# Signed queries, first one-hot tables on GpSimd, and a normalisation by a power in a four-block kernel

### What does this kernel compute?

```python
I = relu(q_i @ k_i.T) weighted by idx_w          # +inf in a window of 64 tokens, -inf ahead
_, idx = top_k(I, 96)                            # keys and values per query token
key_c, value, kr_sel = (c_kv @ W_uk)[idx], (c_kv @ W_uv)[idx], (x @ W_kr)[idx]
key_r = rotate(softplus(kr_sel)); query_r = rotate(softplus(c_q @ W_qr))
scores = (query_c . key_c + query_r . key_r) * 96 ** -0.5
out = softmax(scores) @ value @ W_out            # 8 heads
x = layernorm(x + out)                           # (x - mean) / sqrt(var + 1e-5)
```

### What does the change do?

The copies that transpose the queries multiply them by the negated scale, so scores come out scaled and with their sign turned; the mask adds +1e30 instead of -1e30, a minimum takes the place of the maximum, and the exponential uses that minimum as its bias with a scale of -1. The multiplication that made the bias is gone. The first one-hot tables are compared on GpSimd, three steps ahead, in six buffers; the second ones stay on VectorE, in three buffers, with a semaphore of their own. In the attention's layernorm GpSimd raises var + 1e-5 to the power -0.5 and makes the shift; ScalarE's root and VectorE's reciprocal and shift are gone there.

```diff
-SLOTS = {"OH": 3, "Gs": 4, "Vg": 5, "P": 4, "PT": 3}
+AHEAD_OH = 3
+SLOTS = {"OH": 6, "OH2": 3, "Gs": 4, "Vg": 5, "P": 4, "PT": 3}
...
 def pe_attention(pe, s, m, bank):
...
         pe.wait_ge(s["oh"], f + 1)
+        if r >= 12:
+            pe.wait_ge(s["oh2"], 4 * b + r - 11)
...
 def act_attention(act, s, m, bank):
...
-            act.activation(dst, filled()[:, :].rearrange("p (h g t) -> p h g t", h=4, t=4), ACT.Copy).then_inc(s["prep_act"], 1)
+            act.activation(dst, filled()[:, :].rearrange("p (h g t) -> p h g t", h=4, t=4), ACT.Copy, scale=-SCALE).then_inc(s["prep_act"], 1)
         elif what == "norm":
-            act.wait_ge(s["st"], 4 * p + 4)
-            act_root(act, s, m, 4 * p)
             act_divided(act, s, m, m.X0, p, 4 * p, p)
...
-        act.activation(Pk, ..., ACT.Exp, scale=SCALE, bias=m.mx[:, k % SLOTS["P"], 1:2],
+        act.activation(Pk, ..., ACT.Exp, scale=-1.0, bias=m.mx[:, k % SLOTS["P"], 0:1],
...
 def dve_attention(v, s, m, bank, dv):
...
         elif what == "norm":
-            dve_divided(v, s, m, dv, m.X0, p, 4 * p, p)
+            v.wait_ge(s["ln_sh"], p + 1)
+            dve_divided_tile(v, s, m, m.X0, p, 4 * p)
...
     def one_hot(k):
...
-        t = v.tensor_scalar(m.OH[:, slot, :], at, c("iotap")[:, few:few + 1], None, ALU.is_equal)
-        if t0 >= 192:
-            few = 4 if t0 < 224 else 2
-            t = v.tensor_scalar(m.OH2[:, slot, :], at, c("iotap")[:, few:few + 1], None, ALU.is_equal)
-        t.then_inc(s["oh"], 1)
+        v.tensor_scalar(m.OH2[:, n % SLOTS["OH2"], :], m.BC[:, b % 2, (t0 - 64) * 32:(t0 - 64) * 32 + 512],
+                        c("iotap")[:, few:few + 1], None, ALU.is_equal).then_inc(s["oh2"], 1)
...
-                                   scale=1.0, scalar=LOW, op0=ALU.add, op1=ALU.max, accum_out=mx[:, 0:1]).then_inc(dv.up(), 1)
+                                   scale=1.0, scalar=HIGH, op0=ALU.add, op1=ALU.min, accum_out=mx[:, 0:1]).then_inc(s["mx"], 1)
         else:
-            v.tensor_reduce(mx[:, 0:1], bk[:, 0:width], AX, ALU.max).then_inc(dv.up(), 1)
-        v.wait_ge(dv.sem, dv.n)
-        v.tensor_scalar(mx[:, 1:2], mx[:, 0:1], -SCALE, None, ALU.mult).then_inc(s["mx"], 1)
+            v.tensor_reduce(mx[:, 0:1], bk[:, 0:width], AX, ALU.min).then_inc(s["mx"], 1)
...
 def pool_attention(g, s, m):
...
+        elif what == "norm":
+            lo = 4 * p
+            g.wait_ge(s["st"], 4 * p + 4)
+            g.tensor_scalar(m.rstd[:, lo:lo + 4], m.mv[:, lo:lo + 4, 1], 1e-5, None, ALU.add).then_inc(gp.up(), 1)
+            g.wait_ge(gp.sem, gp.n)
+            g.tensor_tensor(m.rstd[:, lo:lo + 4], m.rstd[:, lo:lo + 4], m.c("half"), ALU.pow).then_inc(s["ln_rt"], 1)
+            g.wait_ge(s["ln_rt"], p + 1)
+            g.tensor_tensor(m.shift[:, lo:lo + 4], m.mv[:, lo:lo + 4, 0], m.rstd[:, lo:lo + 4], ALU.mult).then_inc(gp.up(), 1)
+            g.wait_ge(gp.sem, gp.n)
+            g.tensor_scalar(m.shift[:, lo:lo + 4], m.shift[:, lo:lo + 4], -1.0, None, ALU.mult).then_inc(s["ln_sh"], 1)
...
+    def one_hot(k):
...
+        if f >= SLOTS["OH"]:
+            g.wait_ge(s["gath"], f - SLOTS["OH"] + 1)
+        g.tensor_scalar(m.OH[:, f % SLOTS["OH"], :], m.BC[:, b % 2, (t0 - 64) * 32:(t0 - 64) * 32 + 512],
+                        m.c("iotap")[:, few:few + 1], None, ALU.is_equal).then_inc(s["oh"], 1)
...
     for k in range(TURNS):
+        if k + AHEAD_OH < NSTEP:
+            one_hot(k + AHEAD_OH)
         for p, x in PIECES[k]:
             piece(p, x)
```

More of the change, by code:

```diff
@@ L21 @@
 LOW = -3.0e38
+HIGH = 3.0e38
 class Tally:
@@ L68, in constants @@
     put("eps", np.full((128, 1), 1e-5))
+    put("half", np.full((128, 4), -0.5))
     put("mpi", np.full((128, 1), -np.pi))
@@ L82, in constants @@
                 m = np.concatenate([m, sf[None] > tok[:, None]], 1)
-            put(f"mask{t0 if t0 < 96 else r}", np.where(m, 0.0, -BIG))
+            put(f"mask{t0 if t0 < 96 else r}", np.where(m, 0.0, BIG))
     return np.ascontiguousarray(np.concatenate(cols, 1)), at
@@ L251, in attention_memory @@
     m.BC = sb("BC", [128, 2, 6144], BF16)
-    m.OH, m.OH2 = sb("OH", [128, SLOTS["OH"], 512], BF16), sb("OH2", [128, SLOTS["OH"], 512], BF16)
+    m.OH, m.OH2 = sb("OH", [128, SLOTS["OH"], 512], BF16), sb("OH2", [128, SLOTS["OH2"], 512], BF16)
     m.Gs, m.Vg = sb("Gs", [128, SLOTS["Gs"], 512]), sb("Vg", [128, SLOTS["Vg"], 4, 32])
@@ L288, in sp_attention @@
             sp.wait_ge(s["oh"], FAR[STEP_OF[b - 2, 15]] + 1)
+            sp.wait_ge(s["oh2"], 4 * (b - 1))
         sp.dma_start(m.BC[:, o, :], m.idxd[b, :].partition_broadcast(128)).then_inc(s[f"g_b{o}"], 16)
@@ L432, in gather @@
         bk = bank[at]
-        hot, hot2 = m.OH[:, f % SLOTS["OH"], :], m.OH2[:, f % SLOTS["OH"], :]
+        hot, hot2 = m.OH[:, f % SLOTS["OH"], :], m.OH2[:, (4 * b + r) % SLOTS["OH2"], :]
         if t0 < 96:
@@ L688, in score @@
         act.wait_ge(s["mx"], k + 1)
-        act.activation(Pk, Pk if far else bank[RING["score", k]][:, 0:width], ACT.Exp, scale=SCALE, bias=m.mx[:, k % SLOTS["P"], 1:2],
+        act.activation(Pk, Pk if far else bank[RING["score", k]][:, 0:width], ACT.Exp, scale=-1.0, bias=m.mx[:, k % SLOTS["P"], 0:1],
                        accum_out=m.SM[:, (k // 4) % 3, k % 4:k % 4 + 1]).then_inc(s["exp"], 1)
@@ L843, in one_hot @@
         b, r = STEPS[k]
-        if k not in FAR:
+        if r < 12:
             return
[L846 to L849, removed]
+        n, t0 = 4 * b + r - 12, 16 * r
+        few = 4 if t0 < 224 else 2
+        if r == 12:
             v.wait_ge(s[f"g_b{b % 2}"], 16 * (b // 2 + 1))
-        if f >= SLOTS["OH"]:
-            v.wait_ge(s["gath"], f - SLOTS["OH"] + 1)
-        t = v.tensor_scalar(m.OH[:, slot, :], at, c("iotap")[:, few:few + 1], None, ALU.is_equal)
-        if t0 >= 192:
-            few = 4 if t0 < 224 else 2
-            t = v.tensor_scalar(m.OH2[:, slot, :], at, c("iotap")[:, few:few + 1], None, ALU.is_equal)
-        t.then_inc(s["oh"], 1)
+        if n >= SLOTS["OH2"]:
+            v.wait_ge(s["gath"], FAR[STEP_OF[(n - SLOTS["OH2"]) // 4, 12 + (n - SLOTS["OH2"]) % 4]] + 1)
+        v.tensor_scalar(m.OH2[:, n % SLOTS["OH2"], :], m.BC[:, b % 2, (t0 - 64) * 32:(t0 - 64) * 32 + 512],
+                        c("iotap")[:, few:few + 1], None, ALU.is_equal).then_inc(s["oh2"], 1)
     def gathered(k):
@@ L998, in piece @@
             rotate(p, x[1])
+    def one_hot(k):
+        if k not in FAR:
+            return
+        b, r = STEPS[k]
+        f, t0 = FAR[k], 16 * r
+        few = 3 if t0 < 96 else 1 if t0 < 128 else 0
+        if r == 4:
+            g.wait_ge(s[f"g_b{b % 2}"], 16 * (b // 2 + 1))
+        if f >= SLOTS["OH"]:
+            g.wait_ge(s["gath"], f - SLOTS["OH"] + 1)
+        g.tensor_scalar(m.OH[:, f % SLOTS["OH"], :], m.BC[:, b % 2, (t0 - 64) * 32:(t0 - 64) * 32 + 512],
+                        m.c("iotap")[:, few:few + 1], None, ALU.is_equal).then_inc(s["oh"], 1)
     g.memset(m.zero[:, :], 0.0).then_inc(s["zero"], 1)
@@ L1043, in dve_divided, with dve_divided_tile @@
                            op0=ALU.mult, op1=ALU.mult).then_inc(s["ln_sh"], 1)
+    dve_divided_tile(v, s, m, dst, p, lo)
+def dve_divided_tile(v, s, m, dst, p, lo):
     v.tensor_scalar(dst[:, 4 * p, :], m.Y[:, 4 * p, :], m.mv[:, lo, 0:1], m.rstd[:, lo:lo + 1], ALU.subtract, ALU.mult).then_inc(s["ln_nv"], 1)
@@ L2122 @@
 m_en m_t1 m_gx m_hea m_sm m_y m_gtt""".split()
-DVE_SEMS = """prep_dve dve angle rt logit oh gs mx os y st ln_st ln_sh ln_nv
+DVE_SEMS = """prep_dve dve angle rt logit oh2 gs mx os y st ln_st ln_sh ln_nv
 e_place e_xt e_ht w_v w_dve n_wg n_xp n_ga n_uv n_ev n_yv m_ct m_lt m_lg m_ge m_hg m_hev m_pr m_ot m_yb""".split()
-POOL_SEMS = """pool blank zero src kt rotg e_one w_pool n_set n_xb ln_gg m_we1""".split()
+POOL_SEMS = """pool blank oh zero src kt rotg e_one w_pool n_set n_xb ln_gg m_we1""".split()
 def program(nc, x, a, f0, a1, f1, const, out):
```

### What did one profiled run look like?

How to read it: one execution, slowest core, us unless ns; L and a number is a source line. 1 busy time by engine, 2 the same in 40 slices (tenths; PEclk the granted TensorE clock), 3 DMA queues, 4 the chain that set the end, 5 groups by cost and what they waited for, 6 DMA issues and landing times. The chain is left out here.

```text
span 833.8 us, 17771 instructions
## 1 busy us (share of the span) xinstructions
PE 643.8 (77%) x6846; PEld 442.1 (53%) x6901; DVE 477.6 (57%) x1613; ACT 351.2 (42%) x973; POOL 151.3 (18%) x250
## 2 busy tenths in 40 slices
PE   4459896889968989698889536998893993598980
PEld 2236554665546746366566336787682593233350
DVE  1696845766657767568566332444437236335767
ACT  2535435464354654545544402333225135533345
POOL 1420006200053000350000061001335023011003
PEclk9659956989759998589899757999996597799995
DMA  8022020020200201002000162000131000003601
GB/s 283 0 78 77 2 78 1 3 78 2 78 1 2 78 2 52 28 2 79 2 3 3 42 207 85 2 26 17 27 84 51 0 2 0 0 1 78 127 1 51
DMA packets 23450, 36.10 MB, mean 43 GB/s; under 512 B 6724, under 2 KB 15048, under 8 KB 22344
## 3 DMA queue, kind: packets, MB, share of 16 engines
q1 hardware_dynamic: 21832, 32.73, 12.7%
q0 software_dynamic: 1536, 2.23, 0.9%
HBM read 29.54 MB, written 5.28 MB: 42 GB/s over the span
## 5 line engine op out<-in xcount | busy, mean ns | idle before, releaser
L689 ACT ACTIVATE P<-P,mx 128x256 f32<-128x256 f32 (+1 forms) x96 | 49.2, 513 | 141.0 <-DVE mx L882 141.0
L864 DVE TENSOR_TENSOR Gs<-bank,GT 128x512 f32<-128x512 f32 x96 | 66.1, 689 | 60.7 <-PE bank L450 56.4
L469 PE MATMUL bank<-KL,QT 128*128 128x128 f32 (+1 forms) x256 | 57.4, 312 | 15.0 <-ACT Vg L682 10.5
L450 PE MATMUL bank<-OH,KG 128*128 128x512 bf16 x155 | 49.2, 415 | 10.3 <-DVE mx L882 7.2
L469 PEld LDWEIGHTS bank<-KL,QT 128*128 128x128 f32 x256 | 45.8, 224 | 18.9 <-ACT Vg L682 6.4
L506 PE MATMUL bank<-C,P 128*128 128x128 f32 (+1 forms) x128 | 44.3, 346 | 7.5 <-ACT P L689 7.5
L500 PE MATMUL bank<-C,Gs 32*128 32x32 f32 x384 | 44.1, 237 | 3.3 <-ACT Vg L682 3.3
L678 ACT ACTIVATE PT<-bank 128x256 f32<-128x256 f32 (+1 forms) x128 | 44.2, 345 | 4.3 <-PE bank L508 3.2
L484 PE MATMUL bank<-Gs,QT 128*32 128x128 f32 x768 | 43.9, 303 | 0.0
L500 PEld LDWEIGHTS bank<-C,Gs 32*128 32x128 f32 x384 | 33.2, 146 | 17.9 <-issue 10.6
L877 DVE CUSTOM_DVE_ANT_0 P<-bank,C 128x256 f32<-128x256 f32 (+1 forms) x96 | 40.5, 422 | 3.2 <-PE bank L484 3.2
(11 more groups left out here) (348 smaller groups left out, 1630.8 us busy)
## 6 DMA issues: line engine op xcount, KB each, us to landing
BC<-idxd SPq DMA_DIRECT2D x8, 1536.0 KB, 6.3
GB<-gt_d SPq DMA_DIRECT2D x8, 512.0 KB, 14.1
W<-L_ffn_W SPq DMA_DIRECT2D x2, 1024.0 KB, 6.9
ys_d<-Ys SPq DMA_DIRECT2D x23, 64.0 KB, 1.5
xs_d<-zero SPq DMA_DIRECT2D x5, 256.0 KB, 7.2
XT<-x_features SPq DMA_DIRECT2D x4, 256.0 KB, 7.7
result<-X SPq DMA_DIRECT2D x4, 256.0 KB, 2.3
C<-shape_constants SPq DMA_DIRECT2D x1, 800.0 KB, 8.3
```

The source lines that it names most:

```text
L450: t = pe.matmul(bk[:, :], part, one, start=(n == 0), stop=(n == len(terms) - 1))
L469: t = pe.matmul(bk[:, 0:near], rows, m.KL[:, q, s0:s0 + near], start=True, stop=True)
L689: act.activation(Pk, Pk if far else bank[RING["score", k]][:, 0:width], ACT.Exp, scale=SCALE, bias=m.mx[:, k % SLOTS["P"], 1:2], accum_out ...
L864: v.tensor_tensor(m.Gs[:, f % SLOTS["Gs"], :].rearrange("p (t k) -> p t k", k=32), bank[RING["gather", k]][:, :].rearrange("p (t k) -> p t ...
```

### How fast was the old version?

| | |
|---|---|
| time, median of 3 runs | 832.88 us (832.78 to 835.7) |
| the profiled execution's own time | 835.57 us |
| its span | 833.8 us |
| mean granted TensorE clock | 0.834 |
| busy in the span: TensorE, VectorE, ScalarE, GpSimd | 643.8, 477.6, 351.2, 151.3 us |
| busy from 140 to 240 us: TensorE, VectorE, ScalarE, GpSimd | 87.25, 64.78, 49.19, 13.05 us |
| busy from 240 to 340 us: TensorE, VectorE, ScalarE, GpSimd | 86.60, 68.13, 47.84, 17.79 us |

### What did the forecast say?

It took TensorE, busy over 80% of the attention loop, as the bound, its waits and clock as the gain. Some 13 us, some 5 us and a few us of clock made about 20 of 832.9 us: 813 us, range 797 to 827.

### Faster or slower?

Change in run time: -3.1%.

The changed kernel takes 812.27 us (median of 4 runs, 809.21 to 814.74) beside 834.29 us for the kernel before (4 runs): a ratio of 0.9694, with a 95% interval of 0.9653 to 0.9735 (the quotient of the two medians is 0.974). Its profiled execution took 812.46 us, with a span of 810.7 us at a mean granted TensorE clock of 0.846, where before had 833.8 us at 0.834.

The account below looks back on a forecast made before the run.

Parts of the forecast that it names:

- 18 us of shorter waits: TensorE's waits in the attention loop: some 13 us on maxima and exponentials, some 5 us behind copies of Vg, would go.
- A few us from a higher clock: Attention loop: TensorE's clock gives back a few us when it waits less, on top of the shorter waits.
- Some 13 us of the waits on maxima and exponentials go.: Attention loop: of TensorE's 21.5 us of waits ending with VectorE's maxima or ScalarE's exponentials, some 13 us go.
- Some 5 us behind the normalisation: Attention loop: some 5 of TensorE's 10.5 us behind ScalarE's copies of Vg go, where the normalisation stalls ScalarE.
- Most of the 52 us is off the path, since VectorE idles anyway.: VectorE in the attention loop: of 33 us of first tables and 19 us of multiplications removed, most saves no time.
- A table costs at most about 1.5 us on GpSimd.: GpSimd in the attention loop: 96 tables at most 144 us over 417 us, judged from a 0.77 us half-width rotation.
- the rival: GpSimd's shared order stalls TensorE 8 us per pair of batches, adding 32 us: about 845 us; slower by over 0.5%: 0.07.

### Why was the prediction right in its sum and wrong in its terms?

The forecast was about 20 us less, 813 us, with a range of 797 to 827; measured were 812.3 us. The direction and the size came out, but the sum was put together wrongly: it had 18 us of shorter waits and a few us of clock, and the traces show some 13 and some 11. That the two errors cancel is luck.

**The main cause.** In the attention TensorE waits less, and it runs for longer at the higher of its clock's two levels (2.4 and 1.2 GHz); each gives about half of the gain. Both come from the signed queries and the tables on GpSimd: these two without the power gave 27 us. From 53 us to the last residual sum, 414.7 us before and 390.5 after, its idle time fell from 61 to 45 us (some 3 of the 61 are products that the trace lacks), and the time at the lower level, by the mean clock of 0.85 and 0.88, from 124 to 94 us. Where TensorE was busy this is worth about 11 us, an estimate from its clock and busy time in each half microsecond. The clearest place are eight steps early in the attention that took 31.0 us at a mean clock of 0.68 before and 20.6 us at 1.00 after, nearly half of the 23 us that the span lost. There TensorE had waited 1.5 us for a one-hot table that stood behind the top-32 search in VectorE's order, and the clock fell behind this wait. That the clock is the carrier there was shown by filling this one wait with useless products in the kernel before: the table came no sooner, the stretch fell to 23.5 us at 1.00, and the time by 7 us (ratio 0.9922, interval 0.9892 to 0.9951).

**"A few us from a higher clock": the mis-sized term.** It was meant as an extra on top of shorter waits, and it is about 11 us; the filled wait alone shows 7. Which waits bring the clock down is open. In another stretch, 36.0 us at 0.60 before, the kernel with the sign and scale alone took 30.9 us at 0.81, but the changed kernel 34.9 us at 0.64, where the clock fell early, behind waits that were the same in both (0.3 and 0.95 us).

**"Some 13 us of the waits on maxima and exponentials go."** They went from 21.5 to 13.1 us, so 8.4 us. The mechanism held: with the sign and scale alone in the queries the kernel takes 0.9792 of the time before (16 us), with the first tables alone on GpSimd 0.9824 (13 us), with both 0.9664 (27 us). In the profiled runs these are not a sum: the attention ended 24.1, 19.2 and 26.2 us earlier. For the sign it is mostly the shorter link, 0.11 us from the maximum to the exponential in place of 0.31: with a multiplication of the same length put back behind the signal, 0.9844 remained. For the tables, having them three steps ahead but still on VectorE did not mend the eight steps (29.6 us at 0.71); the runs of that kernel spread too widely for a verdict on its time.

**"Some 5 us behind the normalisation": the step that failed.** I took the table loads of ScalarE's root for the stall. TensorE's waits behind ScalarE's copies of the gathered tile Vg, 10.5 us, stayed at 10.4, and with the power alone no difference was shown (0.998, interval 0.9935 to 1.0025, which leaves room for a gain of up to 5 us). The power and the three operations around it take 2.0 us on GpSimd from the statistics to the shift, as long as the load, root, reciprocal and shift that they replace, with VectorE and ScalarE both waiting for the result; what is saved is only the load back to the exponential. With the signed queries and the tables on GpSimd but ScalarE's root kept, the kernel took 808.9 us. One wait of TensorE at a normalisation was 1.67 us there and 1.88 us with the power, and the clock behind it 1.00 and 0.74; whether the power costs time in the changed kernel is not settled.

**"Most of the 52 us is off the path, since VectorE idles anyway."** By size it looks so, since 22 us of time came from it. But 16 us came from taking away the 20 us of multiplications, so idle time of VectorE did not show what its work was worth: much of that idle time is itself waiting within the loop. Ahead of its scaling of the gathered rows alone VectorE idled 60.7 us in the kernel before, 56.4 of these until TensorE's gather was done.

**"A table costs at most about 1.5 us on GpSimd."** It costs 1.58 us, just beyond the bound, which was taken from a rotation of half the width. The room on average and the lead covered it: TensorE waited 0.3 us in all for a table in the changed kernel, 3.1 us with ScalarE's root kept (2.8 of these in one wait) and 4.2 us with the tables alone. So the rival, tables and rotations that delay each other until TensorE stalls by 8 us for each pair, did not come.

The Trainium skill's "GPSIMD Engine Reference", section "4.1 Engine selection", has one-input operations on GpSimd at roughly line rate and two-input ones at about half the speed of VectorE. This case does not agree for the comparison: 1.58 us there against 0.36 us on VectorE.

### What carries over to other kernels?

Look for the waits of the busiest engine that are followed by slower products of the same shape, and price them by the whole stretch until the products are fast again; filling one wait of 1.5 us was worth 7 us here. The length of a wait does not give that price: equal waits were followed by either level of the clock. Take work out of the link between two engines first, and then work that stands ahead of such a link in an engine's order; moving it to an engine that needs four times as long was fine here, with room on that engine and a lead of three steps. The operation that replaced a table load brought no gain that the runs show: the engines that wait for its result did not get it sooner.

### What did the runs show of the hardware?

A comparison of 128x512 bf16 against a value per partition takes 1.56 us (median) on GpSimd and 0.345 us on VectorE. A power of 128x4 values takes 1.04 us on GpSimd, where a multiplication of the same size takes 0.20.

With the tables on GpSimd, some of VectorE's operations with two inputs in SBUF took longer. The sums of the index scores before and after (min/median/max ns):

```profile
L738 DVE SCALAR_TENSOR_TENSOR I<-RL,WP,I x36: 274/419/499, 23.5 to 377.0; 128x192 f32<-128x192 f32 x24, 128x64 f32<-128x64 f32 x12
```

```profile
L743 DVE SCALAR_TENSOR_TENSOR I<-RL,WP,I x36: 274/419/744, 23.5 to 355.8; 128x192 f32<-128x192 f32 x24, 128x64 f32<-128x64 f32 x12
```

The Trainium skill's "SBUF — State Buffer", section "Who interferes with whom", says that a VectorE instruction with two inputs in SBUF contends with a GpSimd instruction that reads SBUF, and that the order of issue decides which of the two blocks. The trace agrees in direction: the longest of these sums went from 0.50 to 0.74 us with the median unchanged. The rise goes with the tables: the longest is 0.87 us with the tables alone on GpSimd, and 0.50 us with the sign alone and with the power alone.
